# Cross-attention with a routed FFN: the router's group sums kept in PSUM, and one residual row tile computed ahead of the choice of experts

**Profile.** The page is one execution under the profiler, slowest core; times in us unless marked ns, Lnnn a source line. Parts: engine busy times, 40 slices in busy tenths (PEclk is TensorE's granted clock), DMA queues, the critical chain, the costliest instruction groups (busy, mean ns, idle before and its releaser), DMA issues.

```text
span 290.4 us, 3997 instructions
## 1 busy us (share of the span) xinstructions
PE 276.2 (95%) x1340; PEld 219.9 (76%) x1340; DVE 197.5 (68%) x451; ACT 139.3 (48%) x252; POOL 71.3 (25%) x78
## 2 busy tenths in 40 slices
PE   8899897999999998999999999999999999999992
PEld 3666666678677777899988888888888888888871
DVE  3689999899899989787574553476754443443441
ACT  4664944936948078637843732432332332332300
POOL 3433293294361045312720000004100000000022
PEclk9999999999999999999999999999999999999999
DMA  6991865963791322400000000001200000000002
GB/s 206 380 373 58 301 242 196 347 254 112 257 349 55 135 87 61 144 1 20 8 4 0 2 0 0 0 0 72 74 1 0 0 0 0 0 0 0 2 34 111
DMA packets 14592, 28.23 MB, mean 97 GB/s; under 512 B 1320, under 2 KB 2088, under 8 KB 14576
## 3 DMA queue, kind: packets, MB, share of 16 engines
q1 hardware_dynamic: 13120, 24.02, 23.2%
q0 software_dynamic: 1456, 4.00, 4.5%
HBM read 21.59 MB, written 6.43 MB: 96 GB/s over the span
## 4 chain that ended last, share of the span: by engine, by line
PE 80%; DVE 12%; ACT 4%; issue 2%; POOL 0%; POOLq 0%; ACTq 0%
PE E L1058 12%; PE E L1059 12%; PE E L1060 12%; PE X L1058 8%; PE X L1059 7%; PE X L1060 7%; PE P L1059 5%; PE P L1060 5%; PE P L1058 5%; PE P L1128 2%; DVE bn L684 1%; PE P L1084 1%; DVE xrow L706 1%; DVE nmax L674 1%; DVE attT_lo L715 1%
## 5 line engine op out<-in xcount | busy, mean ns | idle before, releaser
L533 ACT ACTIVATE att<-E,b1c 128x512 f32<-128x512 f32 (+1 forms) x32 | 21.1, 660 | 53.3 <-PE E L1060 53.3
L469 ACT ACTIVATE w_hi<-w_raw 128x512 fp32r<-128x512 f32 (+1 forms) x40 | 25.1, 630 | 35.5 <-PE P L1060 35.1
L396 POOL DMA_INDIRECT out<-xrow,id_put x8 | 8.5, 1067 | 131.7 <-DVE xrow L955 130.3
L909 DVE TENSOR_TENSOR w_lo<-w_raw,w_hi 128x512 fp32r<-128x512 f32 x32 | 22.1, 690 | 14.1 <-ACT w_hi L469 14.1
L904 DVE TENSOR_TENSOR w_lo<-w_raw,w_hi 128x512 fp32r<-128x512 f32 x32 | 22.0, 687 | 6.7 <-ACT w_hi L466 6.1
L1058 PE MATMUL E<-xT_hi,w_hi 128*128 128x512 f32 x64 | 24.9, 389 | 0.0
L1059 PE MATMUL E<-xT_lo,w_hi 128*128 128x512 f32 x64 | 24.9, 389 | 0.0
L1060 PE MATMUL E<-xT_hi,w_lo 128*128 128x512 f32 x64 | 24.9, 389 | 0.0
L466 ACT ACTIVATE w_hi<-w_raw 128x512 fp32r<-128x512 f32 (+1 forms) x40 | 24.7, 622 | 0.0
L335 POOL TENSOR_TENSOR xT_lo<-xT_raw,xT_hi 128x512 fp32r<-128x512 f32 x16 | 20.4, 1291 | 14.2 <-ACT xT_hi L420 14.1
L1058 PE MATMUL E<-attT_hi,w_hi 128*128 128x384 f32 (+1 forms) x64 | 23.5, 366 | 0.0
(11 more groups left out here) (272 smaller groups left out, 712.2 us busy)
## 6 DMA issues: line engine op xcount, KB each, us to landing
xT_raw<-in_xT SPq DMA_DIRECT2D x4, 1024.0 KB, 7.1
xrow<-in_x SPq DMA_DIRECT2D x4, 1024.0 KB, 9.3
w_raw<-in_w1T SPq DMA_DIRECT2D x4, 1024.0 KB, 9.8
w_raw<-in_w2T SPq DMA_DIRECT2D x4, 1024.0 KB, 11.7
out<-xrow SPq DMA_DIRECT2D x16, 256.0 KB, 3.4
ctx_raw<-in_ctxT SPq DMA_DIRECT2D x2, 512.0 KB, 8.0
ctx_raw<-in_ctxT SPq DMA_DIRECT2D x2, 256.0 KB, 3.4
hot<-in_ctxT SPq DMA_DIRECT2D x1, 512.0 KB, 4.7
```

Source lines behind the costliest of these rows:

```text
L396: pool.indirect_dma_start(out_rows[:, :], bass.IndirectOffsetOnAxis(ap=id_put[:, r:r + 1], axis=0), xg[:, r, :], None, bounds_check=N - 1, ...
L469: act.activation(w2_hi[:, slot], w2_raw[:, bass.ds(f, 1), :].rearrange("p a h -> p (a h)"), ACT.Copy).then_inc(done, 1)
L533: act.activation(g[:, slot, cols], h_ps[slot][:, cols], ACT.Gelu, bias=b1c[:, bass.ds(f, 1)]).then_inc(gelu_ok, 1)
L909: dve.tensor_tensor(w2_lo[:, slot], w2_raw[:, bass.ds(f, 1), :].rearrange("p a h -> p (a h)"), f32(w2_hi[:, slot]), ALU.subtract).then_inc ...
```

**Timings so far.**

| what | us |
|---|---|
| time, median of 3 runs | 292.76 (292.67 to 292.87) |
| the profiled execution, its time | 292.13 |
| its span | 290.4 |
| PE, DVE, ACT, POOL busy | 276.2, 197.5, 139.3, 71.3 |
| lg times scale (L725) in the four batches | 1.31, 0.98, 0.19, 0.19 |
| plus the second half (L727) in the four batches | 1.21, 1.21, 1.25, 0.19 |
| var_eps (L692) of 128x4, beside one vef (L756) of 128x1 | 1.43, 0.15 |

**Computes.**

```python
# x: (4, 512, 512), ctx: (4, 512, 256); D = 128, E = 8 experts, CAP = 128, F = 2048
q = einsum('bnc,dc->bnd', ctx, Wq) + bq
k = einsum('bnc,dc->bnd', ctx, Wk) + bk
attention = softmax(einsum('bnd,bmd->bnm', q, k), axis=-1)
x = x + einsum('bln,bmn->blm', layernorm(x), attention)        # x1
h = layernorm(x).reshape(-1, 512)                              # 2048 tokens
logits = h @ router_w.T
top_p, top_i = top_k(softmax(logits), 2)
# first 128 tokens of each expert are kept; a kept token goes through the FFN
y = gelu(buf @ w1.T + b1) @ w2.T + b2
x = x + sum over the token's kept experts of top_p * y
```

**Patch.**

`lg2` in SBUF is gone. The sum over groups is written to 16 unused columns of each row tile in the bank it is read from, and the two operations after it read it there. The semaphore that lets TensorE write the bank again (`g4_ok`) is raised two operations later. In the two passes with b = 0 and b = 1, `x1(b, 3)` now stands between `logits_max` and `choice`; the last pass keeps its order.

```diff
-        lg2 = sb("lg2", [P, 2, LT, 2 * E])
...
         G_ps, L_ps = Pb[0], Pb[1]
+
+        lg_ps = L_ps[:, :].rearrange("p (t g) -> p t g", t=LT)[:, :, 2 * E:4 * E]
...
             def take_l(b):
                 dve.wait_ge(g4_done, b + 1)
-                dve.tensor_reduce(lg2[:, b % 2], by_group(L_ps, 2 * E), AX.X, ALU.add).then_inc(g4_ok, 1)
+                chain(dve.tensor_reduce(lg_ps, by_group(L_ps, 2 * E), AX.X, ALU.add))
 
             def logits_max(b):
                 tiles = slice(LT * b, LT * b + LT)
+                chain(dve.tensor_tensor(lgt[:, :, :], lg_ps[:, :, 0:E],
+                                        rstd[:, tiles].unsqueeze(2).to_broadcast([P, LT, E]), ALU.mult))
+                dve.tensor_tensor(raw[:, tiles, :], lgt[:, :, :], lg_ps[:, :, E:2 * E], ALU.add).then_inc(g4_ok, 1)
                 dve.wait_ge(g4_ok, b + 1)
-                chain(dve.tensor_tensor(lgt[:, :, :], lg2[:, b % 2, :, 0:E],
-                                        rstd[:, tiles].unsqueeze(2).to_broadcast([P, LT, E]), ALU.mult))
-                chain(dve.tensor_tensor(raw[:, tiles, :], lgt[:, :, :], lg2[:, b % 2, :, E:2 * E], ALU.add))
...
                     take_g(nb)
                     take_l(b)
-                    logits(b)
+                    logits_max(b)
                     x1(b, 3)
+                    choice(b)
```

**Outcome.** New time over old: 0.9932, so faster.

The changed kernel takes 291.01 us (median of 5 runs, 290.10 to 291.12) against 292.71 us (292.62 to 292.87): 1.70 us less by the medians. The ratio of all runs to those of before is 0.9932, 95% interval 0.9916 to 0.9949, that is 1.5 to 2.5 us less, 2.0 us by the means (290.75 against 292.73). The profiled execution took 291.07 us, its span 289.3 us, against 292.13 and 290.4.

The account below looks back on a forecast made before the run. TensorE sets the end, waiting 2.39 us for VectorE at the turn to batch 1. Of 2.1 us gained, one-hots leave 1.9 and a vef hold 0.9; it took 1.1, giving 291.65 us, range 290.8 to 292.5.

Parts of the forecast that it names:

- Where it acts: Turn from batch 0 to batch 1: TensorE waits for VectorE twice, 1.36 us for x1 and 1.03 for k's low part.
- The hold by GpSimd: Two small additions behind the group sums, 1.31 and 1.21 us, fall to about 0.2 each; VectorE gains about 2.1 us.
- the feared hold of operations in place: Operations reading and writing PSUM in place stay held, costing 0.2 us more in each of four batches; about 293.5 us.
- The rule it read from the rows: Low parts of attT, reading PSUM, took 0.64 us each beside GpSimd, not held; one PSUM operand should free the additions.
- the hold of the small vef operation: VectorE reaches vef near 43.4, inside GpSimd's 1.03 us power, which may hold it until 44.34, leaving about 0.9 us.
- the two one-hot operations of the choice: Choice's one-hot operations on VectorE stay held to GpSimd's ends, leaving about 1.9 of the 2.1 us.
- the 0.9 to 1.9 us that it named: Range of the whole gain: about 1.9 us after the one-hots' hold, about 0.9 if vef is held too.
- The move of x1: By itself removes only the first wait; k's low part comes behind the same sum of work, so the second grows.
- The later batches: TensorE does not wait at these places there, so their shorter VectorE work is slack.

**Why the prediction was right in direction and too small.**

The prediction took a gain of 1.1 us, 291.65 us, in a range of 290.8 to 292.5; the medians gave 1.70 us, 291.01, and the mean of the five runs, 290.75, lies just under the range. The main cause of the measured gain is that two small VectorE operations of batch 0, the product of the logits with the row scale and the addition behind it, are no longer held to the end of GpSimd's operations: 1.31 and 1.21 us became 0.19 and 0.19 once one input of each is in PSUM. VectorE's chain, counted from the group sums in front of these two, then reaches the low part of k, on which TensorE waits, 1.63 us earlier. With the sums in PSUM alone and the old order the kernel took 291.04 us, against 291.01 with the whole change and 292.7 before; with both parts for batch 0 alone it took 291.09.

- **Where it acts, right.** The prediction put the gain at the turn from batch 0 to batch 1, where TensorE waited 1.36 and 1.03 us for VectorE. The two traces separate there: TensorE, 0.53 us later than before at the start of the run, is 1.05 us earlier at the energies of batch 1, and 1.1 us earlier at the end.
- **The hold by GpSimd, right.** It expected 2.1 us back from the two operations (it calls both additions; the first is the product); 2.13 us came, and in all four batches of the changed kernel each took 0.19 us, so the feared hold of operations in place did not appear. The rule it read from the rows, that an operation with one input in PSUM is not held, was tested by itself: with the sums in SBUF and only the product's output in PSUM the product still took 1.32 us, the addition behind it 0.19.
- **The step that failed: the hold of the small vef operation.** This operation adds a constant to a variance (128x1); GpSimd's power, which makes the row scale of batch 1, runs beside it. The prediction held that VectorE would reach vef inside the power and might be held there until the power ends, leaving 0.9 of 1.9 us, and took 1.1. The sum is off as well: vef ended at 45.46 before (45.31 and 0.15), so a hold to the power's end at 44.34 would have left 1.1 us, and the 1.1 it took is the full hold. There was none: in the changed kernel vef took 0.15 us, starting 0.05 us ahead of the power; with the sums in PSUM and x1 in its old place it ran in 0.15 us from 43.99, wholly inside a power of 43.39 to 44.42. That term, 1.0 us in the prediction's sum, was not there.
- **A smaller term that it left out.** Two operations after vef VectorE does wait for that power, since there it reads the power's result, the row scale: this operation starts about 0.4 us later than it would otherwise have. With 0.1 us more in x1 and the two one-hot operations of the choice (0.2 predicted), 2.13 - 0.1 - 0.4 gives the 1.63 us. The gain in the traces so lies near the upper end of the 0.9 to 1.9 us that it named, not at the 1.1 it took.
- **The move of x1, half right.** It said that the move by itself removes the first wait and lets the second grow. Both happened: one wait of 2.01 us. But the sum of VectorE's work did not stay the same: x1 fills time in which the one-hots are held anyway (0.95 us instead of 1.61), and the low part of k came 0.66 us earlier. No gain followed in the median (293.28 us, ratio 1.0008), as behind that wait the granted clock of TensorE fell to 0.50 in the profiled execution, which cost 1.6 us. With the same move and the wait filled with three repeated turns of the logits, the clock stayed at 1.00 and the kernel took 291.88 us. In the whole change the wait left over is 1.03 us, and the clock stayed at 1.00 behind it. By the traces the move adds 0.24 us to the sums in PSUM; the times do not resolve it.
- **The later batches, right.** Their shorter VectorE work was called slack; with the change in batch 0 alone the traces give 1.5 us against 1.6. Whether the last 0.1 us is theirs, the times do not resolve.

What stays open: why two of the five runs of the changed kernel are 0.6 to 1.0 us faster than the other three, and with them why the means give 2.0 us where the traces account for 1.6. Between the two profiles the first loads alone move the start by 0.5 us, but those two runs left no trace.

**What to carry to other kernels.**

Where a short VectorE operation takes several times its usual time, look at whether it ends together with a GpSimd operation; if it reads two SBUF operands, leaving one of them in PSUM can be enough, as it was here, where moving its output there was not. Before a wait is removed, look for the next wait on the same engine: if the two only merge into a longer one, TensorE can lose more to a fallen clock than the removed wait was worth, and repeating harmless work in the gap can bring the gain out (291.88 us with it, 293.28 without).

**What the hardware showed that was not expected.**

- The granted clock of TensorE fell to 0.50, of its two levels the 1.2 GHz one, behind single idle stretches of 2.01 us (x1 moved alone) and 1.85 us (the whole change, but with the sums in SBUF and only the product's output in PSUM), though not every time: of ten executions of each of these two kernels six have mean granted clocks of 0.991 to 0.993 and are 1.6 us longer on average than the other four, which have 0.996 to 0.999. Behind two stretches of 1.36 and 1.03 us with work of about 2 us between them, and behind single ones of 1.03 and 0.70 us, it stayed at 1.00. One fall cost 1.6 us: matmuls of 512 columns followed each other at 0.43 instead of 0.23 us. The Trainium skill, page "TensorE: Matmul & The Clock Gate", section "What's actually happening", describes the clock as throttled by default and released by activity; the fall behind the idle stretches here agrees.
- Not all small VectorE operations with everything in SBUF are held: vef, 128x1, took 0.15 us inside GpSimd's power, while var_eps, 128x4, took 1.43 us beside GpSimd's split of the context. Whether the size or the kind of GpSimd operation decides, these runs do not show.
